# A graph-attention kernel: x is transposed back and its mean goes in as a bias, and ScalarE weighs more slots

**Profile.** How to read it: one execution, slowest core, us unless ns; L and a number is a source line. 1 busy time by engine, 2 the same in 40 slices (tenths; PEclk the granted TensorE clock), 3 DMA queues, 4 the chain that set the end, 5 groups by cost and what they waited for, 6 DMA issues and landing times.

```text
span 491.2 us, 5829 instructions
## 1 busy us (share of the span) xinstructions
PE 410.5 (84%) x1623; PEld 240.3 (49%) x1634; DVE 320.2 (65%) x812; ACT 198.3 (40%) x647; POOL 220.8 (45%) x230
## 2 busy tenths in 40 slices
PE   5889899968999985866897896759999968999790
PEld 2333344323444431223563575528777747777580
DVE  1016152240597782675679697999999999998720
ACT  2212222221334430003353550329788739877350
POOL 4000000000057203777436457626777878787520
PEclk9999999997999998688998997969999998999996
DMA  8999999999999999999999838734788478775600
GB/s 249 379 413 409 411 411 410 410 358 386 394 415 349 385 390 414 407 403 406 404 406 409 330 100 280 277 115 136 251 280 259 145 250 286 235 235 176 213 22 24
DMA packets 54545, 150.20 MB, mean 306 GB/s; under 512 B 14654, under 2 KB 19518, under 8 KB 54512
## 3 DMA queue, kind: packets, MB, share of 16 engines
q1 hardware_dynamic: 25376, 69.35, 36.9%
q0 software_dynamic: 20064, 59.62, 35.2%
q10 hardware_dynamic: 9072, 20.84, 11.0%
HBM read 137.50 MB, written 21.11 MB: 323 GB/s over the span
## 4 chain that ended last, share of the span: by engine, by line
DVE 25%; DMA 22%; PE 18%; SPq 17%; issue 9%; POOL 5%; ACT 1%; POOLq 0%; DVEq 0%; ACTq 0%
DMA arena<-in_adj_dram 14%; SPq L439 12%; DVE row L1173 8%; DVE lg L1176 8%; PE bank L624 7%; PE bank L600 4%; POOL arena L548 3%; DMA row_x<-in_x_dram 3%; SPq L448 3%; DMA row_x<-in_x_dram,near 2%; PE bank L699 2%; DMA kv_table<-row 2%; PE bank L715 2%; POOL out_dram L555 1%; DMA arena<-kv_table,near 1%
## 5 line engine op out<-in xcount | busy, mean ns | idle before, releaser
L548 POOL DMA_INDIRECT arena<-kv_table,near x114 | 124.5, 1092 | 51.4 <-issue 39.6
L624 PE MATMUL bank<-w,xT 128*128 128x512 f32 x256 | 118.0, 605 | 2.3 <-DMA w<-in_L_gnn_Wks_dram 2.3
L1004 DVE MAX8 keys<-bank 128x8 int32<-128x128 f32 x112 | 24.8, 283 | 95.3 <-PE bank L603 95.3
L600 PE MATMUL bank<-arena,digit 128*128 128x512 bf16 x213 | 59.2, 422 | 29.5 <-POOL arena L511 11.7
L881 ACT ACTIVATE arena<-arena,pr 128x64 f32<-128x64 f32 x296 | 73.3, 336 | 0.0
L624 PEld LDWEIGHTS bank<-w,xT 128*128 128x128 f32 x256 | 47.6, 196 | 50.7 <-issue 50.2
L1173 DVE TENSOR_TENSOR row<-arena,bank 128x1024 f32<-128x1024 f32 (+4 forms) x32 | 64.4, 2012 | 8.8 <-DMA arena<-kv_table,near 8.7
L699 PE MATMUL bank<-ident,arena 128*128 128x128 f32 x456 | 58.7, 282 | 10.7 <-DVE arena L1225 9.8
L839 ACT COPY row<-bank 128x512 f32<-128x512 f32 x64 | 37.5, 586 | 74.7 <-PE bank L624 71.3
L1176 DVE TENSOR_REDUCE lg<-row 128x16 f32<-128x1024 f32 (+4 forms) x32 | 64.6, 2020 | 1.1
L715 PE MATMUL bank<-wo_sb,oT_sb 128*128 128x256 f32 x256 | 63.1, 390 | 0.0
(11 more groups left out here) (103 smaller groups left out, 401.3 us busy)
## 6 DMA issues: line engine op xcount, KB each, us to landing
arena<-in_adj_dram SPq DMA_DIRECT2D x128, 512.0 KB, 18.5
kv_table<-row ACTq DMA_DIRECT2D x32, 512.0 KB, 7.5
row_x<-in_x_dram ACTq DMA_DIRECT2D x31, 128.0 KB, 6.6
arena<-kv_table,near POOLq DMA_INDIRECT x114, 5.7
w<-in_L_gnn_Wks_dram SPq DMA_DIRECT2D x2, 256.0 KB, 4.4
w<-in_L_gnn_Wvs_dram SPq DMA_DIRECT2D x2, 256.0 KB, 5.6
w<-in_L_gnn_Wqs_dram SPq DMA_DIRECT2D x2, 256.0 KB, 18.7
wo_sb<-in_L_gnn_Wo_dram SPq DMA_DIRECT2D x1, 512.0 KB, 7.8
```

The source lines that it names most:

```text
L548: nc.gpsimd.indirect_dma_start(gathered(t)[:, a, :], None, kv[:, :], bass.IndirectOffsetOnAxis(ap=near[:, place, 1 + a:2 + a], axis=0), bo ...
L600: last = nc.tensor.matmul(packed_ps, digit[:, k, :], halves[:, k * BANK:(k + 1) * BANK, 1], start=(k == 0), stop=False)
L624: last = nc.tensor.matmul(banks[KV + 2 * (n % 2) + j][:], xT[:, n % 2, c, :], w[:, c, j * HK:(j + 1) * HK], start=(c == 0), stop=(c == DC ...
```

**Starting point.**

| | before |
|---|---|
| median of 3 runs | 494.54 us |
| the profiled execution's own time | 493.02 us |
| its span | 491.2 us |
| TensorE busy | 410.5 us (84%) |
| VectorE busy | 320.2 us (65%) |
| ScalarE busy | 198.3 us (40%) |
| GpSimd busy | 220.8 us (45%) |

**Task.**

```python
adj = jnp.maximum(adjacency_matrix, jnp.eye(n))            # 4096 x 4096
keys    = jnp.einsum('nj,hjk->hnk', x, Wks)                # x: 4096 x 256, 8 heads of 64
queries = jnp.einsum('nj,hjk->hnk', x, Wqs)
values  = jnp.einsum('nj,hjk->hnk', x, Wvs)
atts = jnp.einsum('hqk,hmk->hqm', queries, keys) / 8.0
atts = jax.nn.softmax(atts - 1e+16 * (1.0 - adj)[None], axis=-1)
y = x + jnp.einsum('hqm,hmk,hko->qo', atts, values, Wo)
out = (y - mean(y)) / sqrt(var(y) + 1e-5)                  # over the 256 columns
```

**Patch.**

`center` is gone. TensorE transposes x back into columns 0 to 255 of y's bank, and adds a product of x with a column of -1/256 as column 256. ScalarE copies that column out, uses it as the bias of Square, scales it, and uses it as the bias of the last operation. SHARE becomes 5 of 12 slots (from 4), and in the second group half of the slots: of those of tiles 16 to 27, the three tiles with 4 slots go from 1 to 2. So five slots in all go from VectorE to ScalarE, one each in tiles 10, 18, 21, 24 and 25.

```diff
-    SHARE = [0 if t >= 28 or c < 2 else 4 if c == 12 else (c + 1) // 3 for t, c in enumerate(CAP)]
+    SHARE = [0 if t >= 28 or c < 2 else 5 if c == 12 else (c + 1) // 3 if t < GT else c // 2 for t, c in enumerate(CAP)]
...
+        def mean_ps_of(t):
+
+            return banks[Y_PS[t % 2]][:, D:D + 1]
...
-            nc.gpsimd.memset(center[:], -1.0 / D).then_inc(center_flat, 1)
-            pool.wait_ge(center_flat, 1)
-            for c in range(DC):
-                part = center[:, c, c * P:(c + 1) * P]
-                nc.gpsimd.affine_select(out=part, in_=part, compare_op=ALU.not_equal, fill=1.0 - 1.0 / D, base=0,
-                                        pattern=[[-1, P]], channel_multiplier=1).then_inc(center_ok, 1)
+            nc.gpsimd.memset(share[:], -1.0 / D).then_inc(share_ok, 1)
...
                 for c in range(DC):
-                    nc.tensor.matmul(y_ps_of(t), x_turned(t)[:, c, :], center[:, c, :], start=(c == 0), stop=False)
+                    nc.tensor.matmul(y_ps_of(t)[:, c * P:(c + 1) * P], x_turned(t)[:, c, :], ident[:], start=(c == 0),
+                                     stop=False, is_transpose=True)
+                for c in range(DC):
+                    nc.tensor.matmul(mean_ps_of(t), x_turned(t)[:, c, :], share[:], start=False, stop=False)
...
-                nc.scalar.activation(joined_sb[:, r, :], y, ACT.Square, accum_out=squares[:, q, :]).then_inc(squares_ok, 1)
+                nc.scalar.copy(means[:, q, :], mean_ps_of(t)).then_inc(mean_ok, 1)
+                act.wait_ge(mean_ok, t + 1)
+                nc.scalar.activation(joined_sb[:, r, :], y, ACT.Square, bias=means[:, q, 0:1],
+                                     accum_out=squares[:, q, :]).then_inc(squares_ok, 1)
...
-                nc.scalar.activation(joined_sb[:, r, :], y, ACT.Copy, scale=rs4[:, q, 0:1]).then_inc(normed, 1)
+                nc.scalar.activation(shift[:, q, :], means[:, q, :], ACT.Copy, scale=rs4[:, q, 0:1]).then_inc(shift_ok, 1)
+                act.wait_ge(shift_ok, t + 1)
+                nc.scalar.activation(joined_sb[:, r, :], y, ACT.Identity, scale=rs4[:, q, 0:1],
+                                     bias=shift[:, q, 0:1]).then_inc(normed, 1)
```

More of the change, by code:

```diff
@@ L183, in graph_attention_resnorm_kernel @@
         squares = sb("squares", [P, SIDES, 1])
-        center = sb("center", [P, DC, D])
+        share = sb("share", [P, 1])
+        means = sb("means", [P, SIDES, 1])
+        shift = sb("shift", [P, SIDES, 1])
         wo_mean = sb("wo_mean", [P, HC])
@@ L276, in graph_attention_resnorm_kernel @@
         y_ps = sem("y_ps")
-        center_flat = sem("center_flat")
-        center_ok = sem("center_ok")
+        share_ok = sem("share_ok")
+        mean_ok = sem("mean_ok")
+        shift_ok = sem("shift_ok")
         wo_summed = sem("wo_summed")
@@ L723, in _ @@
             pe.wait_ge(wo_ok, 1)
-            pe.wait_ge(center_ok, DC)
+            pe.wait_ge(share_ok, 1)
             pe.wait_ge(kv_copied, 2 * T)
```

**Predicted.** Behind tile 10 of 32 GpSimd's indirect DMAs were taken to pace the kernel; their shift of about 2.7 to 3 us plus 0.5 for the last norm made 3.2 to 3.5, trimmed a little for slack: 497.5 us, range 493.8 to 500.5.

**After the run.** Run time went up by 0.91%.

The kernel after takes 497.76 us (median of 20 runs, 493.78 to 499.76) where the kernel before takes 493.11 us (20 runs, 490.12 to 496.52) in the same series: a ratio of 1.0091, 95% interval 1.0069 to 1.0114. It is slower by 4.65 us.

What follows compares the result with a forecast made beforehand.

Steps and rivals of the forecast that it cites:

- Each norm costs ScalarE about 0.5 us more: ScalarE's norm of each tile: a one-column copy and a one-column product, 0.20 to 0.29 us each, about 0.5 us.
- Each slot costs ScalarE 1.94 us: ScalarE's weighing: each of five moved slots adds a quarter of 7.74 us, 1.94 us.
- The norm of tile 9 is 2.9 us late, GpSimd's store of tile 9 waits for it, and GpSimd's train of indirect DMAs shifts by 2.7 to 3 us: Tile 9's norm moves by 0.5, 1.94 and 0.5 us; GpSimd's store waits, shifting its whole train about 2.7 to 3.
- Behind that, GpSimd paces the kernel to the end, so its shift is the whole price but for the last norm: Behind tile 10, GpSimd's fetches set the end; its shift plus 0.5 us for the last norm gives 3.2 to 3.5.
- VectorE's savings buy nothing: VectorE loses 0.53 us for each moved slot, but where GpSimd sets the pace, so no time is gained.
- The rival of the prediction: VectorE paces up to 404 us, its savings and a shorter TensorE step count: about 491.5 us; faster by over 0.5%: 0.13.
- Nothing comes of TensorE's shorter work: TensorE's centring, 0.86 us a tile, becomes perhaps 0.6; the product with wo already waits for ScalarE's copy: no gain.

Runs made afterwards that it cites:

- the norm's part alone: The kernel after with slots shared as before, leaving only the transposing back and the mean as a bias: 498.63 us, ratio 1.0068.
- TensorE's part alone: The kernel before with TensorE's transposes and one-column product, ScalarE's old norm kept, x's mean not subtracted: 495.21 us, ratio 0.9991.
- its halves: The kernel before with only ScalarE's norm additions (bias zero), 496.79 us, ratio 1.0020; or only TensorE's transposes and one-column product, 495.21 us, ratio 0.9991.

**Why the time rose, and what of the prediction was right.**

The kernel became slower by 0.91% (0.69% to 1.14%), 4.65 us by the medians of 20 runs each. The forecast was 497.5 us, 3.0 above the 494.54 us that three runs had given for the kernel before, in a range of 493.8 to 500.5; the measured time is 497.76. The side and the range were right. That the time came within 0.3 us was partly luck: the kernel before turned out 1.4 us faster in 20 runs, the rise was 1.7 us larger than forecast, and it came in part by a way that the prediction did not have.

Some words first. A slot is one gathered neighbour row for each of the 128 nodes of a tile; VectorE weighs most slots of a tile and ScalarE the rest. For each tile ScalarE takes an exponential of the scores, weighs its slots of the tile before, copies TensorE's sum and norms; GpSimd fetches the rows of later tiles and stores the normed ones. A step is the time from one tile's exponential to the next. Where times of two kernels stand side by side they are counted from the exponential of tile 10, which waits for VectorE in every trace; the other positions in a trace are counted from its start.

The main cause is the work added to ScalarE, an engine that was busy for only 40% of the span: 0.70 us more for each norm and 1.92 us for each slot moved to it. With both together its exponentials come late, and VectorE waits nine times for them, 10.6 us in all, where it never did before, nor in the trace of either half alone. By the times, the new shares alone cost nothing (ratio 0.9982, 0.9950 to 1.0014); the norm's part alone gave 1.0068 (1.0036 to 1.0101), which can't be told from the whole; and with the new norm but one slot, that of tile 10, given back to VectorE the ratio is 1.0017 (0.9989 to 1.0044), clear of the whole. What follows takes the steps of the prediction one by one.

- **Each norm costs ScalarE about 0.5 us more.** Mis-sized: it costs 0.70. The copy (0.17) and the scaling (0.29) were in the forecast. Missing was that the two operations over 256 columns take longer with a bias from a column: the square 473 ns for 389, the last one (also Identity now, for Copy) 563 for 474. The Trainium skill, "ScalarE: Activation LUTs", section "What ACT_TABLE_LOAD costs", gives about 93 ns for each such column operand; the trace nearly agrees, with 84 and 89 ns.
- **Each slot costs ScalarE 1.94 us.** Right: 1.92.
- **The norm of tile 9 is 2.9 us late, GpSimd's store of tile 9 waits for it, and GpSimd's train of indirect DMAs shifts by 2.7 to 3 us.** The wait was right, the shift only at its start. The store waited 2.66 us and came 3.15 us later than before. The next store waited too, 1.36 us, and came 4.60 us later, and the last row of tile 30 went out 5.88 us later, about twice the forecast. With tile 10's slot given back to VectorE the wait was 0.81 us and that last row only 0.63 us later than before.
- **Behind that, GpSimd paces the kernel to the end, so its shift is the whole price but for the last norm.** This is the step that failed. In the kernel before, VectorE works up to the scores of tile 21 without any wait and is the pace there; GpSimd's fetches decide only from about 424 us of the trace to the end. In the kernel after, VectorE waits 6.41 us ahead of those scores: 3.62 for ScalarE's exponentials, 2.06 for GpSimd's rows of tile 21 and 0.73 for TensorE. Tile 21's exponential comes 5.95 us later (83.17 for 77.22 us). Only the 2.06 us are the path of the prediction. Behind tile 21 GpSimd has no part until the last stores: with the stores put one tile later, it issued the last row of tile 30 6.7 us earlier than in the kernel after, earlier even than in the kernel before (125.58 and 126.39 us), and the ratio stayed at 1.0066 (1.0035 to 1.0096).
- **VectorE's savings buy nothing.** Not settled. With the shares alone VectorE waited 2.06 us for the rows of tile 21, yet that tile's exponential came only 1.11 us later, so some of the saving counted there; no time resolves it. The rival of the prediction, that VectorE is the true pace up to 404 us and the time falls to about 491.5, had that pace right for the kernel before, and the saving too (VectorE's weighing took 42.2 us for 44.9); it missed that the change makes VectorE wait.
- **Nothing comes of TensorE's shorter work.** Right as far as the runs can tell: TensorE's part alone gave 0.9991 (0.9965 to 1.0018), and a one-slot step kept its 5.48 us.

The steps show where ScalarE's added work is paid. Those in which it weighs one slot kept their 5.5 or 6.35 us, since there it waits for TensorE and the longer norm fills that wait. Those with two slots went from 6.79 to 7.40, and those that got their second slot by the change from 6.35 to 7.41. From tile 21's exponential to tile 29's the kernel after takes 6.67 us more, by these steps, tile 21's fifth slot (with the norms beside it 2.41) and TensorE's clock (1.52). The waits behind tile 29's exponential then took back 5.07 (from there to the end it is 27.66 us for 32.73), and 1.60 are left. With the 5.95 us ahead of tile 21's exponential that makes 7.55 us from tile 10's exponential to the end, in one pair of executions; an earlier start of this stretch, by 2.35 us and within the scatter, hid a part.

One part of the rise is TensorE's clock, which the prediction did not have at all. TensorE waits for the fifth slot of the two tiles with 12 slots, its granted clock falls, and its next products run slower: the steps to the exponentials of tiles 13 and 24 take 1.68 and 1.52 us more than before. The timeline of TensorE in the kernel after, behind tile 21:

```profile
424.35 0.66 PE L701 MATMUL bank<-ident,arena 128*128 128x128 f32 x4 [1.25 <-ACT arena L886]
424.84 0.38 PE L714 MATMUL bank<-ident,row 128*128 128x128 f32 x2
425.06 0.54 PE L717 MATMUL bank<-share,row 128*128 128x1 f32 x4
425.68 3.52 PE L720 MATMUL bank<-wo_sb,oT_sb 128*128 128x256 f32 x8
...
432.69 1.99 PE L720 MATMUL bank<-wo_sb,oT_sb 128*128 128x256 f32 x8
```

The eight products with wo take 3.52 us for 1.99; the granted clock averaged 1.00 from 421 to 424 us, 0.73 and 0.70 in the two stretches of 3 us behind it, and 1.00 again from 430.

What stays open. First, the norm's own share of the 0.91%: with the norm's part alone the ratio was 1.0068 (1.0036 to 1.0101), yet its halves gave 1.0020 (0.9986 to 1.0054) and 0.9991 (0.9965 to 1.0018), and the kernel with the norm's part and four of the five slots 1.0017 (0.9989 to 1.0044). From tile 10's exponential on, the traces have 2.2 us over before with the norm's part alone and 1.9 with those four slots as well, nearly the same, so the difference of the ratios lies either ahead of that point or in the scatter of runs; no run settles which. So it is not shown how much of the rise the norm would bring without the slots. Second, how often the clock falls in ordinary executions is known from single traces only.

**What to carry to other kernels.**

An engine that is busy for 40% of the span can still be short of time: count the length of its step beside that of its neighbours, in the stage where work is added, and see in which steps it waits at all. Here the steps in which it waits took up nearly all of the addition (5.48 to 5.50 us for a norm that is 0.70 longer), and the steps in which it doesn't paid most of it (6.79 to 7.40). Then ask which engine stands still when this one is late: what counted ahead of tile 21 was the time that VectorE, busy without a break before, stood waiting. And when a delay is traced to one wait, ask which engine would be next if that wait were gone: here the wait of GpSimd's store was forecast well, and with that wait gone the kernel was still slow.

**What the runs showed of the hardware.**

**The same idle time of TensorE did not always cost it its clock.** In the kernel after it was busy for 1.75 of 3 us ahead of tile 10's last slot and its granted clock averaged 0.78 and 0.66 in the next two stretches of 3 us. In the kernel with the later stores it was busy for the same 1.75 us, with the clock kept (windows: busy us of each engine, then the granted clock, DMA share, GB/s):

```profile
339.93:342.93 3.00, 1.75 (x16) 1.37 (x14) 2.86 (x9) 3.00 (x13) 1.38 (x2) 1.00 0.74 288
342.93:345.93 3.00, 2.88 (x19) 2.59 (x18) 2.32 (x3) 2.35 (x9) 1.34 (x2) 1.00 0.00 0
```

At tile 21 of that kernel it fell again (7.17 us for the step that takes 5.5), and with tile 10's slot put back it fell in neither place. A fall costs 1.5 to 1.7 us here.

**VectorE holds up GpSimd's indirect DMAs.** One takes GpSimd about 1.0 us, but up to 2.42 in the rows below when it starts inside VectorE's product of weights and values, whose two inputs both lie in SBUF. The timeline of VectorE in the kernel after:

```profile
372.79 1.76 DVE L1236 TENSOR_TENSOR arena<-arena,pr 128x1536 f32<-128x1536 f32 x1
```

and that of GpSimd in the same kernel:

```profile
371.65 1.00 POOL L550 DMA_INDIRECT arena<-kv_table,near  x1 [0.31 <-issue]
372.96 2.42 POOL L537 DMA_INDIRECT row_x<-in_x_dram,near  x1 [0.31 <-issue]
```

The issue that starts 0.17 us into the product takes 2.42 us. In the kernel before, 16 of the 17 issues that take over 1.3 us start inside this product, while the 82 that start inside VectorE's product of keys and queries (one of its inputs lies in PSUM) or its sum take 1.04 us at most. GpSimd's 178 indirect DMAs from the table and of x and the results average 1021 to 1092 ns by their lines, and 1056 to 1121 in the kernel after, so which of them meet VectorE can move the train by some microseconds (an estimate: 178 times the difference of some 30 ns is 5 us). The Trainium skill, "SBUF — State Buffer", section "🔬 SBUF: two separate sides", says that a VectorE operation with two SBUF inputs and a GpSimd operation that reads SBUF exclude each other on a shared port. These rows agree with that if the issue of an indirect DMA, whose row numbers (`near`) lie in SBUF, counts as such an operation; no run here tests that.
